# Expert weights as whole 32 KB rows, spaced gathers and spread scatters in a recurrent layer with routed experts

**Trace summary.** One profiled execution on the slowest core, in us unless ns is written; L12 is line 12 of the kernel. 1 busy time (PEld: TensorE's weight loads), 2 busy tenths in 40 slices (PEclk: granted clock), 3 DMA queues, 4 the chain that ended last, 5 costly groups with the idle time before them and its releaser, 6 DMA issues.

```text
span 3538.3 us, 48008 instructions; the slowest of 8 cores (3365.0 to 3538.3 us)
## 1 busy us (share of the span) xinstructions
PE 2810.3 (79%) x17697; PEld 1704.0 (48%) x17697; DVE 1416.7 (40%) x2513; ACT 1065.4 (30%) x1725; POOL 528.0 (15%) x569
## 2 busy tenths in 40 slices
PE   4667566665449999999999989999898999989900
PEld 2223222222226656667566655555655556565600
DVE  6778878778223444434434301111111111111178
ACT  5654555543123433434434111111111111111112
POOL 0000000000330000000000122222322223232152
PEclk9788878787769999999999999999999999999955
DMA  8987787876405756310110498877788787888699
GB/s 186 116 136 130 101 143 126 137 131 152 146 12 96 104 87 109 48 49 25 37 37 25 143 333 276 280 286 282 256 281 294 269 291 257 278 275 270 216 286 385
DMA packets 110178, 627.21 MB, mean 177 GB/s; under 512 B 13744, under 2 KB 13872, under 8 KB 65728
## 3 DMA queue, kind: packets, MB, share of 16 engines
q0 software_dynamic: 66368, 467.29, 53.4%
q1 hardware_dynamic: 43584, 156.85, 12.3%
HBM read 639.22 MB, written 165.22 MB: 227 GB/s over the span
## 4 chain that ended last, share of the span: by engine, by line
PE 63%; issue 12%; DVE 11%; DMA 6%; another core or an unknown queue 4%; ACT 3%; DVEq 0%; SPq 0%; ACTq 0%; POOL 0%; POOLq 0%
PE ps L717 15%; PE ps L701 14%; PE ps L674 12%; PE ps L660 12%; PE ps L573 4%; PE ps L639 3%; DMA y<-cx 3%; PE ps L540 2%; DMA x_f<-xc 1%; DMA Wr_s<-Wr 1%; DVE xm_k L987 1%; DVE ngc L1008 1%; DVE num L1037 1%; DVE xm_r L987 1%
## 5 line engine op out<-in xcount | busy, mean ns | idle before, releaser
L701 PE MATMUL ps<-xT,w1s 128*128 128x256 bf16 x4992 | 629.8, 288 | 82.4 <-issue 63.1
L701 PEld LDWEIGHTS ps<-xT,w1s 128*128 128x128 bf16 x4992 | 510.1, 103 | 203.8 <-issue 113.8
L717 PE MATMUL ps<-w2s,he 128*128 128x512 bf16 x2496 | 545.0, 379 | 3.1 <-issue 1.1
L660 PE MATMUL ps<-xk,cwk 128*128 128x256 bf16 x4096 | 463.2, 274 | 88.7 <-issue 63.0
L921 ACT ACTIVATE he<-ps 128x512 bf16<-128x512 f32 x312 | 181.0, 597 | 1129.3 <-PE ps L701 861.0
L660 PEld LDWEIGHTS ps<-xk,cwk 128*128 128x128 bf16 x4096 | 402.2, 98 | 147.1 <-issue 96.1
L674 PE MATMUL ps<-cwv,kc 128*128 128x512 bf16 x2048 | 449.5, 379 | 0.0
L717 PEld LDWEIGHTS ps<-w2s,he 128*128 128x128 bf16 x2496 | 241.5, 98 | 294.0 <-issue 8.6
L1325 DVE COPY xT<-ps 128x1024 bf16<-128x1024 bf16 x78 | 53.9, 691 | 674.1 <-PE ps L541 658.6
L1218 DVE TENSOR_TENSOR kc<-rel 128x512 bf16<-128x512 f32 x256 | 174.8, 688 | 366.8 <-ACT rel L902 291.4
L674 PEld LDWEIGHTS ps<-cwv,kc 128*128 128x128 bf16 x2048 | 199.7, 98 | 237.9
(11 more groups left out here) (186 smaller groups left out, 2602.2 us busy)
## 6 DMA issues: line engine op xcount, KB each, us to landing
bw<-w POOLq DMA_DIRECT2D x16, 4096.0 KB, 38.9
ys<-yo SPq DMA_DIRECT2D x39, 512.0 KB
x_f<-xc SPq DMA_DIRECT2D x8, 2048.0 KB, 6.8
x<-x_f SPq DMA_DIRECT2D x32, 512.0 KB, 3.4
s_f<-x SPq DMA_DIRECT2D x32, 512.0 KB, 2.7
cx<-x SPq DMA_DIRECT2D x32, 512.0 KB
cs<-s_f SPq DMA_DIRECT2D x32, 512.0 KB
y<-cx SPq DMA_DIRECT2D x32, 512.0 KB, 14.7
```

The lines of the kernel that those rows point to most:

```text
L660: m = e.matmul(ps[bk][:, C2 * f:C2 * (f + 1)], cwk[j // 4][:, kk, col:col + P], xk2[:, kk, :], start=(kk == 0), stop=(kk == 7))
L701: m = e.matmul(ps[bk][:, 256 * f:256 * (f + 1)], w1s[i][j // 2][:, kk, col:col + P], xT[i][:, kk, :], start=(kk == 0), stop=(kk == 7))
L717: m = e.matmul(ps[4 + 2 * tt + nh][:], he[:, kk, P * tt:P * (tt + 1)], w2s[i][kk // 4][:, kk % 4, 512 * nh:512 * (nh + 1)], start=(kk == 0 ...
```

**Starting point.**

| what | before |
|---|---|
| timed runs, median of 3 | 3552.19 us |
| profiled execution | 3539.86 us |
| its span (slowest core, core 3) | 3538.3 us |
| fastest core's span (core 5) | 3365.0 us |
| TensorE matmul busy | 2810.3 us (79%) |
| GpSimd busy | 528.0 us (15%) |
| moved by the DMA engines | 627.21 MB, mean 177 GB/s |

**Task.**

```python
xn = _layernorm(x)                       # x: (8, 4096, 1024)
s = _L0_attn_ref(xn, ...)                # time mix (wkv recurrence), then channel mix
g = _silu(_L0_ffn_ref(xn, router_w, w1, w2))
x = x + s * g
...
# channel mix, in _L0_attn_ref
kc = jnp.square(jax.nn.relu(xk @ cm_Wk)) # 1024 -> 4096
rc = jax.nn.sigmoid(xr @ cm_Wr)
x = x + rc * (kc @ cm_Wv)
...
# _L0_ffn_ref: 8 experts, the best 2 per token
logits = tokens @ router_w.T
topk_vals, topk_idx = jax.lax.top_k(logits, TOP_K)
weights = jax.nn.softmax(topk_vals, axis=-1)
h = jnp.einsum('td,edf->etf', tokens, w1)          # 1024 -> 2048
h = jax.nn.gelu(h, approximate=False)
out_all = jnp.einsum('etf,efd->etd', h, w2)        # 2048 -> 1024
output = jnp.sum(weights[:, :, None] * gathered, axis=1)
```

**Modification.** The bf16 expert weights lie as one row of 32 KB per expert and partition for `w1` and one for `w2`, and one indirect DMA each fills a buffer. Where a block has the expert of the block two before it, its row index is put beyond the last row, and the bounds check passes the transfer over. Each gather waits for a point in the block before. The 64 scatters are issued 8 per chunk over the first 8 chunks of the second stage, each behind a `cwk` step of TensorE, and casts of expert weights follow between them.

```diff
-            for t in range(NT):
-                for k in range(2):
+            for q2 in range(8):
+                for j in range(8):
+                    bk, nth = fill["cwk", q2, 2 * j]
+                    e.wait_ge(full[bk], nth + 1)
+                    t, k = 4 * q2 + j // 2, j % 2
                     e.indirect_dma_start(slots, bass.IndirectOffsetOnAxis(ap=dest[:, t, k:k + 1], axis=0),
                                          tokid[:, t:t + 1], None).then_inc(scat_st, 16)
...
+                if q2 > 0 and n_moe < len(moe):
+                    bw, w, ei = moe[n_moe]
+                    e.dma_start(bw[P * ei:P * (ei + 1), :],
+                                w[P * ei:P * (ei + 1), :]).then_inc(cast_moe, 16)
+                    n_moe += 1
...
+            last_row = e.to_reg(NE * P - 1)
             for b in range(NB):
...
                 if b >= 2:
-                    bk, nth = fill["trx", b - 2, 1]
-                    e.wait_ge(full[bk], nth + 1)
-                for h in range(2):
-                    e.indirect_dma_start(xg[i][:, h, :], None, xn_b,
...
+                    bk, nth = fill["l2", b - 2, 3]
+                    e.wait_ge(full[bk], nth + 1)
+                e.indirect_dma_start(xg[i][:, 0, :], None, xn_b,
...
+                if b >= 1:
+                    bk, nth = fill["l1", b - 1, 1]
+                    e.wait_ge(full[bk], nth + 1)
+                e.indirect_dma_start(xg[i][:, 1, :], None, xn_b,
...
+                if b >= 1:
+                    bk, nth = fill["l1", b - 1, 3]
+                    e.wait_ge(full[bk], nth + 1)
...
-                for q in range(4):
-                    if b >= 2:
-                        bk, nth = fill["l1", b - 2, 2 * q + 1]
-                        e.wait_ge(full[bk], nth + 1)
-                    e.indirect_dma_start(flat(w1s[i][q][:]), None, bw1[q],
...
-                if b >= 2:
-                    bk, nth = fill["l2", b - 2, 3]
-                    e.wait_ge(full[bk], nth + 1)
-                for q in range(4):
-                    e.indirect_dma_start(flat(w2s[i][q][:]), None, bw2[q],
...
+                e.indirect_dma_start(w1s[i][:].rearrange("p q k n -> p (q k n)"), None, bw1,
+                                     bass.IndirectOffsetOnAxis(ap=widx[:, b:b + 1], axis=0),
+                                     bounds_check=last_row, oob_is_err=False
+                                     ).then_inc(w1_ld[i], 16)
+                if b >= 1:
+                    bk, nth = fill["l1", b - 1, 6]
+                    e.wait_ge(full[bk], nth + 1)
+                e.indirect_dma_start(flat(w2s[i][:]), None, bw2,
+                                     bass.IndirectOffsetOnAxis(ap=widx[:, b:b + 1], axis=0),
+                                     bounds_check=last_row, oob_is_err=False
+                                     ).then_inc(w2_ld[i], 16)
...
-                    if j % 2 == 0:
-                        e.wait_ge(w1_ld[i][j // 2], use)
+                    if j == 0:
+                        e.wait_ge(w1_ld[i], use)
...
-                    if kk % 4 == 0:
-                        e.wait_ge(w2_ld[i][kk // 4], use)
+                    if kk == 0:
+                        e.wait_ge(w2_ld[i], use)
...
-                e.tensor_copy(widx[:], ebf[:]).then_inc(v_seq, n.up())
+                wrow, wsame = wide[:, 320:320 + NB], wide[:, 384:384 + NB]
+                e.tensor_copy(wrow, ebf[:]).then_inc(v_seq, n.up())
+                e.tensor_tensor(wsame[:, 2:NB], ebf[:, 2:NB], ebf[:, 0:NB - 2],
+                                ALU.is_equal).then_inc(v_seq, n.up())
+                e.wait_ge(v_seq, n.n)
+                e.scalar_tensor_tensor(wrow[:, 2:NB], wsame[:, 2:NB], 4.0 * NE * P, wrow[:, 2:NB],
+                                       ALU.mult, ALU.add).then_inc(v_seq, n.up())
+                e.wait_ge(v_seq, n.n)
+                e.tensor_copy(widx[:], wrow).then_inc(v_seq, n.up())
```

More of the change, by code:

```diff
@@ L160, in build_nc @@
     cwv_in = dram_in("cWv", [4, P, 8 * 1024])
-    w1_in = dram_in("w1", [4, NE * P, 4096])
-    w2_in = dram_in("w2", [4, NE * P, 4096])
+    w1_in = dram_in("w1", [NE * P, 8 * FE])
+    w2_in = dram_in("w2", [NE * P, 8 * FE])
     y = nc.dram_tensor("y", [T, E], F32, kind="ExternalOutput").ap()
@@ L167, in build_nc @@
     bcwv = dram_tmp("bcwv", [4, P, 8 * 1024], BF16)
-    bw1 = [dram_tmp(f"bw1_{q}", [NE * P, 4096], BF16) for q in range(4)]
-    bw2 = [dram_tmp(f"bw2_{q}", [NE * P, 4096], BF16) for q in range(4)]
+    bw1 = dram_tmp("bw1", [NE * P, 8 * FE], BF16)
+    bw2 = dram_tmp("bw2", [NE * P, 8 * FE], BF16)
     xn_b = dram_tmp("xn_b", [T, E], BF16)
@@ L283, in build_nc @@
     assert wv_off + 64 * KB <= 200 * KB + 128
[L285 to L288, removed]
+    w1s = [at(f"w1s{i}", [P, 4, 8, 512], BF16, o) for i, o in enumerate((0, wv_off))]
+    w2s = [at(f"w2s{i}", [P, 16, E], BF16, o + 32 * KB) for i, o in enumerate((0, wv_off))]
     xg = [at(f"xg{i}", [P, 2, E], BF16, (64 + 4 * i) * KB) for i in range(2)]
@@ L333, in build_nc @@
         xg_ld = [sem(f"xg_ld{i}") for i in range(2)]
-        w1_ld = [[sem(f"w1_ld{i}_{q}") for q in range(4)] for i in range(2)]
-        w2_ld = [[sem(f"w2_ld{i}_{q}") for q in range(4)] for i in range(2)]
+        w1_ld = [sem(f"w1_ld{i}") for i in range(2)]
+        w2_ld = [sem(f"w2_ld{i}") for i in range(2)]
         ys_st = [sem(f"ys_st{i}") for i in range(2)]
@@ L364, in gpsimd_program @@
             e.dma_start(slots.rearrange("(p c) one -> p (c one)", p=P), xidx[:]).then_inc(zero_st, 16)
-            moe = [(bw, w, q, r) for q in range(4) for bw, w in ((bw1, w1_in), (bw2, w2_in))
-                   for r in range(2)]
+            moe = [(bw, w, ei) for ei in range(NE) for bw, w in ((bw1, w1_in), (bw2, w2_in))]
             fixed = [(bcwr, w_in["cWr"], cast_cwr)]
@@ L381, in gpsimd_program @@
                     elif c < 7:
-                        bw, w, q, r = moe[n_moe]
-                        e.dma_start(bw[q][512 * r:512 * (r + 1), :],
-                                    w[q, 512 * r:512 * (r + 1), :]).then_inc(cast_moe, 16)
+                        bw, w, ei = moe[n_moe]
+                        e.dma_start(bw[P * ei:P * (ei + 1), :],
+                                    w[P * ei:P * (ei + 1), :]).then_inc(cast_moe, 16)
                         n_moe += 1
@@ L390, in gpsimd_program @@
             e.wait_ge(ids_ok, 1)
-            for t in range(NT):
-                for k in range(2):
+            for q2 in range(8):
[3 more added lines that the diff above has]
+                    t, k = 4 * q2 + j // 2, j % 2
                     e.indirect_dma_start(slots, bass.IndirectOffsetOnAxis(ap=dest[:, t, k:k + 1], axis=0),
                                          tokid[:, t:t + 1], None).then_inc(scat_st, 16)
-            q2 = 1
-            while n_moe < len(moe):
-                bk, nth = fill["cwk", q2, 0]
-                e.wait_ge(full[bk], nth + 1)
[L399 to L403, removed]
+                if q2 > 0 and n_moe < len(moe):
+                    bw, w, ei = moe[n_moe]
+                    e.dma_start(bw[P * ei:P * (ei + 1), :],
+                                w[P * ei:P * (ei + 1), :]).then_inc(cast_moe, 16)
+                    n_moe += 1
             e.wait_ge(scat_st, 16 * 2 * NT)
@@ L416, in gpsimd_program @@
                 if b >= 2:
-                    bk, nth = fill["trx", b - 2, 1]
+                    bk, nth = fill["l2", b - 2, 3]
                     e.wait_ge(full[bk], nth + 1)
-                for h in range(2):
-                    e.indirect_dma_start(xg[i][:, h, :], None, xn_b,
-                                         bass.IndirectOffsetOnAxis(ap=xidx[:, 2 * b + h:2 * b + h + 1],
-                                                                   axis=0)).then_inc(xg_ld[i], 16)
-                if b == 0:
+                e.indirect_dma_start(xg[i][:, 0, :], None, xn_b,
+                                     bass.IndirectOffsetOnAxis(ap=xidx[:, 2 * b:2 * b + 1], axis=0)
+                                     ).then_inc(xg_ld[i], 16)
@@ new lines, in gpsimd_program @@
+                if b >= 1:
+                    bk, nth = fill["l1", b - 1, 1]
+                    e.wait_ge(full[bk], nth + 1)
+                e.indirect_dma_start(xg[i][:, 1, :], None, xn_b,
+                                     bass.IndirectOffsetOnAxis(ap=xidx[:, 2 * b + 1:2 * b + 2], axis=0)
+                                     ).then_inc(xg_ld[i], 16)
+                if b >= 1:
+                    bk, nth = fill["l1", b - 1, 3]
+                    e.wait_ge(full[bk], nth + 1)
+                else:
@@ L424, in gpsimd_program @@
                     bk, nth = fill["cwk", N2 - 1, 15]
                     e.wait_ge(full[bk], nth + 1)
-                if b == 1:
-                    bk, nth = fill["cwv", N2 - 1, 3]
-                    e.wait_ge(full[bk], nth + 1)
-                for q in range(4):
-                    if b >= 2:
```

(28 more changed lines are left out.)

**After the run.** Change in run time: -2.9%.

The changed kernel takes 3445.65 us (median of 4 runs, 3429.91 to 3460.82); the ratio to the kernel before, of which a fourth run was taken (median of the four 3544.66 us), is 0.9712, with a 95% interval of 0.964 to 0.9783. Its profiled execution took 3451.27 us, with a span of 3449.7 us.

The account below looks back on a forecast made before the run. TensorE bounds the kernel, held up on die 0 by back-to-back indirect issues; core 3 regains about 150 us in the expert stage and 55 of the burst, cores end near 3335 to 3365, plus 14 us for the timed median: 3370 us, range 3315 to 3450.

Parts of the forecast that it names:

- The expert stage: Second-layer matmuls: core 3 gets back about 150 us (1304.7 to near 1152), core 1 110; core 5 shows TensorE's own rate.
- 55 of the burst's 70: 64 back-to-back scatters: in 70 us TensorE works 12.7; core 3 gets back 55, core 1 about as much of its burst.
- Core 5 a little under its 3365: Core 5's end: a little under 3365 us, with core 3 near 3335 and core 1 near 3360.
- The end: Final combination: the cores reach it together, so nothing is taken off there.
- The way to slower: Expert stage: 32 KB rows move badly or start late; 16 reloading blocks losing 20 us each give 3665; slower by over 1% 0.03.

**Why the prediction was right on the expert stage and wrong on the second stage.**

The time forecast was 3370 us, with a range of 3315 to 3450; 3445.65 us was measured, at the range's upper end, and little more than half of the 182 us forecast came. That the median lies inside the range is partly luck: two of the four runs, 3451.27 and 3460.82 us, lie above it.

- **The expert stage: right, and the main cause of the gain.** The prediction took core 5's 1152 us as TensorE's own rate and gave core 3 150 us and core 1 110 us. Measured: core 3 from 1304.7 to 1151.7 us, core 1 from 1261.7 to 1151.8, and all eight cores between 1151 and 1156 us. The cause is the gathers' issues. With every 8 MB reload kept, the new gathers still hold all cores at 1157.3 to 1165.8 us; with the reloads passed over but the ten old issues per block kept, core 3 stays at 1301.5 us. Four gathers in a row of 32 KB rows give 1151.5 to 1152.3 us on all cores; ten spaced ones of the old width, on a chip where the kernel before loses its time on cores 4 to 7, give 1154.9 and 1161.4 us on cores 4 and 5 and leave cores 6 and 7 at 1206.7 and 1212.8, where 43 and 50% of the gathers came in a row again. So fewer issues suffice, spacing helps where it holds, and the passed-over transfers are worth 5 to 14 us. Whether the wide row itself has a share beside the smaller number wasn't separated.
- **"55 of the burst's 70" us: the step that failed.** The prediction gave core 3 back 55 of the 70 us in which 64 scatters issued in a row hold TensorE up. That stall did go: with no cast in the second stage, spread scatters made that stage 21 to 92 us shorter than the burst, 92 on core 3. But the sum put at nothing what the same lines do to the six late casts, which move from a chunk's start to behind its last scatter. There a 4 MB cast is in flight when the chunk's 512 KB result is stored: on core 3 six stores took 34.0 to 37.8 us, where none with a known landing took over 9.1 before, and the next load, the statistics and TensorE wait behind them. Without the late casts in it the second stage is 91 to 110 us shorter on every core than in the changed kernel. With them it came out 32.5 us longer on core 3 than before (1114.9 to 1147.4), not 55 shorter. The place in the chunk is not all of it: with the casts at the chunk's start again and the scatters still spread, they met loads instead (one took 45.84 us on core 3), and the stage took 1095.1 to 1143.5 us.
- **"Core 5 a little under its 3365": wrong for the same reason.** Core 5 had no stall to win back in the expert stage and paid 57.0 us in the second (1081.1 to 1138.1). It ended at 3424.0 us.
- **The end: wrongly left at zero.** The prediction saw that the cores would reach the last stage together and took nothing off; on core 3 the end then took 194.9 us instead of 179.4. Why isn't shown. With the pass-over alone put into the kernel before, core 3 came to that stage 77 us after the next core and its end took 165.3 us; but there core 2, which came 6 us after core 0, took only 167.9.
- **Core 3's account.** -153.0 in the expert stage, +32.5 in the second, -6.2 between the two, +15.5 at the end and +16.5 before the second stage (911.1 to 927.6) make -94.7 us, its measured difference. The +16.5 goes with the clock of this execution: over the first 930 us core 3's granted clock was 0.76 to 0.78 after and 0.81 to 0.85 before, and the six cores that had 0.81 to 0.84 after began the second stage at 910.8 to 917.0 us.
- **The way to slower didn't come.** It was that blocks wait for their 32 KB rows, 16 times 20 us. But core 3's expert stage is as short as core 5's before (1151.7 and 1152.0 us), and with all 39 blocks reloading it is 14 us longer at most on any core.

How a cast slows a store shows in core 3's packets. From 1068 to 1088 us, with one cast and one store in flight, 64 packets of 32 KB moved on the cast's queue, 4.7 us each, and 64 of 4 KB on the store's, 0.17 us each. On queues, the Trainium skill ("DMA: Bandwidth & Descriptors", section "Queues, rings and completion order") says that each DMA engine takes turns between the queues that have work, a whole packet at a time. This agrees with the 64 packets of each. A 512 KB store is 128 packets of 4 KB; on the core's 16 DMA engines that makes 8 turns of 4.9 us, an estimate of 39 us from these numbers, against the 34.0 to 37.8 measured.

**What to carry to other kernels.**

When a program's cores differ in time, compare the same stage core by core before asking what bounds it: a core without the stall shows the rate to be had, and how much each core can win. Count indirect DMA issues from GpSimd as a possible load on the other engines, and try a few wide ones in place of many in a row. When a diff respaces one kind of transfer, write down where every other transfer in the same instruction stream lands, above all large ones next to a store that frees a buffer.

**What the runs showed of the hardware that was not expected.**

- In a run of 64 indirect scatters, 0.97 us each, TensorE did 11.96 us of work in 79 us, from 1215 us on one matmul every 2 to 5 us, with the DMA engines at a share of 0.26; with the scatters spread out it did 78.11 us in the same stretch. These gaps are not waits for code: on this core's instruction queues in the profile no packet moved between 1151.8 and 1240.5 us, and still the single matmuls went on. Through which path GpSimd's issues hold TensorE up isn't shown.
- The same stall in the expert stage hits one die and not the other: 1200 to 1305 us on cores 0 to 3 and 1152 on cores 4 to 7 where the kernel before was profiled; cores 0 to 3 also take longer on two of the experiments' chips, but on the third cores 4 to 7 do (3445.6 to 3540.4 us, against 3369.0 to 3401.0 on cores 0 to 3). No run explains the difference between the dies.
- A cast of 4 MB from DRAM to DRAM is not hidden in the first stage: six more of them there delayed the second stage by about 205 us on core 3, although no work of TensorE was added there.
- The final stage took 194.9 to 198.1 us after the change, when all cores are in it together, and 177.4 to 196.4 before; the runs don't show what sets it.
